# The attention lead-in: order of the first loads, and who writes the first q's high parts

### What does this kernel compute?

```python
def _L0_xattn_ref(values, keys, query, mask, W_out, b_out):   # H = 16 heads of D = 16, E = 256
    v, k, q = (a.reshape(b, l, H, D) for a in (values, keys, query))
    scores = jnp.einsum('bqhd,bkhd->bhqk', q, k)
    scores = jnp.where(mask == 0, jnp.float32(-1e+20), scores)
    attn = jax.nn.softmax(scores / jnp.float32(E ** 0.5), axis=3)
    out = jnp.einsum('bhqk,bkhd->bqhd', attn, v).reshape(b, l, e)
    return out @ W_out.T + b_out

x = x + _L0_xattn_ref(ctx_1024, ctx_1024, _layernorm(x), mask, W_out, b_out)
x = x + _L0_ffn_ref(_layernorm(x), ...)      # int8-quantised MLP, hidden 1024
x = x + _L1_xattn_ref(_layernorm(x), ...)    # autocorrelation in place of attention
x = x + _L1_ffn_ref(_layernorm(x), ...)      # one shared and eight routed experts, top 2
```

### What does the change do?

- SyncE issues the first mask second and the first ctx third; ident follows, and behind it bo_bc, which before came after the rest of X. Both count on s_ident, so the waits on s_ident go to 32, and those on s_x[2] to 64.
- The transposes of the first q stand directly behind those of the first k. Of the three loads of X's rest, the second and third now come after them.
- VectorE computes the first q's two high parts itself from X, scale and shift, in four operations of 128x256; GpSimd only subtracts for the low part. ScalarE still writes q_rows.
- GpSimd makes the two cast copies of ident later, after `set_live(0)`; `add_bias` no longer waits for s_x[2].

```diff
...
         s_PV = sem("values_weighted")
         s_ov = sem("oT_raw_ready")
         s_oTT = sem("o_back_in_psum")
-        s_rec = sem("row_rec_ready")
+        s_rec = sem("first_q_parts_then_row_rec_ready")
         s_on = sem("o_rows_ready")
         s_oTp = sem("o_transposed")
         s_oT = sem("oT_ready")
...
 
             (a0, a1), (b0, b1), (c0, c1) = GROUPS
             sp.dma_start(X[:, a0:a1, :], x_view[:, a0:a1, :]).then_inc(s_x[0], 16)
+            load_mask(0)
+            load_ctx(0)
             sp.dma_start(ident[:], d["ident"]).then_inc(s_ident, 16)
-            load_ctx(0)
-            load_mask(0)
+            sp.dma_start(bo_bc[:], d["L0_xattn_b_out"].rearrange("(a n) -> a n", a=1).to_broadcast([P, D])).then_inc(s_ident, 16)
             sp.dma_start(X[:, b0:b1, :], x_view[:, b0:b1, :]).then_inc(s_x[1], 16)
             load_mask(1)
             load_ctx(1)
...
 
             load_rows(0)
             turn_k(0)
+            turn_q(0)
             load_rows(1)
-            turn_q(0)
             load_rows(2)
-            sp.dma_start(bo_bc[:], d["L0_xattn_b_out"].rearrange("(a n) -> a n", a=1).to_broadcast([P, D])).then_inc(s_x[2], 16)
             sp.dma_start(woT[:], d["wo0T"].rearrange("(k p) e -> p k e", p=P)).then_inc(s_x[2], 16)
 
             w, mlp = g.cut, g.mlp
...
             pool.wait_ge(s_set, 4)
             for s in range(2):
                 pool.memset(k_split[s][:, :, :, 3, 0:2], SHIFT).then_inc(s_set, 1)
-            pool.wait_ge(s_ident, 16)
-            pool.tensor_copy(ident_b[:], ident[:]).then_inc(s_id, 1)
-            pool.tensor_copy(ident16[:], ident[:]).then_inc(s_id, 1)
 
             def split_k(b):
                 s = b % 2
...
                 s = b % 2
                 rows = q_rows[s][:].rearrange("p t (h e) -> p t h e", h=H)
                 pool.wait_ge(s_qn, b + 1)
+                if b == 0:
+                    pool.wait_ge(s_rec, 1)
+                    pool.tensor_tensor(q_split[s][:, :, :, 2, :], rows, q_split[s][:, :, :, 0, :], ALU.subtract).then_inc(s_q, 3)
+                    return
                 if b >= 2:
                     pool.wait_ge(s_rT, 2 * (b - 1))
                 pool.tensor_copy(q_split[s][:, :, :, 0, :], rows).then_inc(s_q, 1)
...
                 pool.tensor_copy(q_split[s][:, :, :, 1, :], q_split[s][:, :, :, 0, :]).then_inc(s_q, 1)
 
             def add_bias(b):
-                pool.wait_ge(s_x[2], 80)
                 for t in range(NQ):
                     ins = pool.tensor_tensor(X[:, NQ * b + t, :], X[:, NQ * b + t, :], bo_bc[:], ALU.add)
                 ins.then_inc(s_bias, 1)
...
             for B in PHASES:
                 if real(B + 2):
                     set_live(B + 2)
+                if B == -2:
+                    pool.wait_ge(s_ident, 32)
+                    pool.tensor_copy(ident_b[:], ident[:]).then_inc(s_id, 1)
+                    pool.tensor_copy(ident16[:], ident[:]).then_inc(s_id, 1)
                 if B >= 0:
                     cut_piece(pool, g.cut, 2 * (B + 1))
                 if real(B + 1):
...
 
         @block.tensor
         def _(pe):
-            pe.wait_ge(s_ident, 16)
+            pe.wait_ge(s_ident, 32)
             pe.wait_ge(s_id, 2)
             pe.wait_ge(s_set, 6)
 
...
                 if t == 0:
                     pe.wait_ge(s_oT, b + 1)
                     if b == 0:
-                        pe.wait_ge(s_x[2], 80)
+                        pe.wait_ge(s_x[2], 64)
                 for k in range(2):
                     ins = pe.matmul(last_bank(b, t)[:, t * D:(t + 1) * D], oT[:, t, k, :], woT[:, k, :], start=(k == 0), stop=(k == 1))
                 ins.then_inc(s_op, 1)
...
                     v.wait_ge(s_on, m)
                 out = last_bank(b, t).rearrange("p (h e) -> p h e", h=H)
                 v.reciprocal(row_rec[:], out[:, :, DH]).then_inc(s_rec, 1)
-                v.wait_ge(s_rec, m + 1)
+                v.wait_ge(s_rec, m + 2)
                 if b >= 1:
                     v.wait_ge(s_oTp, b)
                 v.tensor_tensor(o_rows[t][:].rearrange("p (h e) -> p h e", h=H), out[:, :, 0:DH],
...
             see_mask(0)
             see_rows_live(0)
             norm_end(0)
+            v.wait_ge(s_lv, 1)
+            for part in (0, 1):
+                for t in range(NQ):
+                    ins = v.tensor_scalar(q_split[0][:, t, :, part, :], X[:, t, :].rearrange("p (h e) -> p h e", h=H), live_scale[0][:, t:t + 1],
+                                          live_shift[0][:, t:t + 1], ALU.mult, ALU.add)
+            ins.then_inc(s_rec, 1)
             for B in PHASES:
                 for hp in range(HP):
                     if B == -1 and hp == 0:
...
                         measure(*GROUPS[1])
                         norm_begin(1)
                     if B == -1 and hp >= HP - MEASURED_IN:
-                        v.wait_ge(s_x[2], 80)
+                        v.wait_ge(s_x[2], 64)
                         lo, hi = GROUPS[2]
                         step = hp - (HP - MEASURED_IN)
                         measure(lo + (hi - lo) * step // MEASURED_IN, lo + (hi - lo) * (step + 1) // MEASURED_IN)
```

### What does the profiler show before the change?

One profiled execution on the slowest core, in us unless ns is written; L12 is line 12 of the kernel. 1 busy time (PEld: TensorE's weight loads), 2 busy tenths in 40 slices (PEclk: granted clock), 3 DMA queues, 4 the chain that ended last, 5 costly groups with the idle time before them and its releaser, 6 DMA issues. The chain is left out here.

```text
span 1154.0 us, 27858 instructions
## 1 busy us (share of the span) xinstructions
PE 1055.8 (91%) x10028; PEld 797.3 (69%) x10028; DVE 841.9 (73%) x2713; ACT 567.6 (49%) x1059; POOL 632.0 (55%) x710
## 2 busy tenths in 40 slices
PE   1599999999869798999999899999999999999996
PEld 0144444445436466876788788898989898989895
DVE  5989999998868996877688786646556656565653
ACT  1388877878747574554585323333333333333331
POOL 4877877877635795999620057712343434342333
PEclk9999999999979899998999899999999999999998
DMA  9768798887549404751639134359999999999995
GB/s 241 167 166 150 153 196 186 172 171 146 178 138 289 129 1 147 232 161 45 148 82 203 42 135 157 130 162 286 260 292 278 310 247 309 254 302 259 295 255 122
DMA packets 243916, 219.15 MB, mean 190 GB/s; under 512 B 157008, under 2 KB 227152, under 8 KB 231776
## 3 DMA queue, kind: packets, MB, share of 16 engines
q1 hardware_dynamic: 227248, 197.70, 63.2%
q0 software_dynamic: 13296, 16.92, 9.4%
q10 hardware_dynamic: 3264, 3.15, 0.8%
HBM read 132.46 MB, written 51.69 MB: 160 GB/s over the span
## 5 line engine op out<-in xcount | busy, mean ns | idle before, releaser
L2315 ACT ACTIVATE moe_hf<-banks,moe_b 128x256 f32<-128x256 f32 (+1 forms) x312 | 124.7, 451 | 252.1 <-PE banks L2367 251.2
L2285 POOL DMA_INDIRECT out_x<-moe_y,slot_owner x71 | 116.2, 1637 | 234.8 <-DVE moe_y L2590 136.9
L751 DVE CUSTOM_DVE_ANT_0 masked<-banks,mask_bias 128x256 f32<-128x256 f32 x512 | 185.9, 420 | 23.9 <-PE banks L573 20.1
L2387 PE MATMUL banks<-shared_w,moe_hT 128*128 128x256 f16 x1512 | 170.6, 273 | 0.6 <-DVE moe_hT L2447 0.6
L2387 PEld LDWEIGHTS banks<-shared_w,moe_hT 128*128 128x128 f16 x1512 | 147.6, 98 | 18.2 <-DVE moe_hT L2447 1.2
L483 ACT ACTIVATE probsT<-banks 128x1024 f32<-128x1024 f32 x128 | 130.7, 1021 | 52.0 <-PE banks L604 52.0
L2447 DVE TENSOR_TENSOR moe_hT<-moe_hf,moe_hT 128x512 f16<-128x512 f32 (+1 forms) x220 | 145.4, 661 | 7.6
L573 PE MATMUL banks<-kT,qT 48*128 48x256 f16 x512 | 92.4, 285 | 44.5 <-DMA qT<-q_split 23.6
L2445 DVE CAST moe_hT<-moe_hf 128x512 f16<-128x512 f32 (+1 forms) x220 | 93.0, 423 | 23.4 <-ACT moe_hf L2315 20.7
L2367 PE MATMUL banks<-moe_rT,moe_w 128*128 128x256 f16 x960 | 108.1, 273 | 1.6 <-DMA moe_b<-in_moe_b 1.6
L2387 PE MATMUL banks<-moe_w,moe_hT 128*128 128x256 f16 x960 | 108.1, 273 | 0.0
(11 more groups left out here) (381 smaller groups left out, 2069.9 us busy)
## 6 DMA issues: line engine op xcount, KB each, us to landing
moe_w<-moe_halves SPq DMA_DIRECT2D x40, 1024.0 KB, 6.0
shared_w<-moe_halves SPq DMA_DIRECT2D x38, 1024.0 KB, 5.3
moe_halves<-shared_w SPq DMA_DIRECT2D x16, 1024.0 KB, 7.3
slots_x<-empty_row SPq DMA_DIRECT2D x1, 9230.0 KB, 43.4
xn_lead<-in_L_ffn_Wfc SPq DMA_DIRECT2D x8, 1024.0 KB, 8.7
xnT_lead<-in_L_ffn_Wproj SPq DMA_DIRECT2D x8, 1024.0 KB, 8.9
moe_b<-in_L_ffn_bproj SPq DMA_DIRECT2D x39, 128.0 KB, 6.4
ctx_rows<-in_ctx SPq DMA_DIRECT2D x16, 256.0 KB, 3.0
```

The lines of the kernel that those rows point to most:

```text
L751: ins = v.tensor_tensor_reduce(masked[2 * j + t][:], psum_s[:, at:at + S], mask_bias[b % 2][:, t, :], 1.0 / SHIFT, -3e38, ALU.add, ALU.max ...
L2285: pool.indirect_dma_start(out=out_rows, out_offset=bass.IndirectOffsetOnAxis(ap=owner[:, s, t:t + 1], axis=0), in_=y[s % 2][:, t, :], in_o ...
L2315: ins = act.activation(hf[p][:, j, 0:width], src, ACT.Gelu_apprx_tanh, bias=bias[:, j:j + 1], scale=1.0 / WSCALE)
L2387: ins = pe.matmul(to, hT[p][:, x, j, t * P:(t + 1) * P], w2[buffer][:, w, j, :], start=(j == 0 and (w, x) == PARTS[0]), stop=(j == J - 1 a ...
```

### How long did it take before?

| what | value |
| --- | --- |
| median of 3 runs | 1153.98 us (1151.96 to 1157.16) |
| the profiled execution, own time | 1155.77 us |
| its span in the trace | 1154.0 us |
| PE busy | 1055.8 us, 91% of the span |
| DVE busy | 841.9 us, 73% |
| POOL busy | 632.0 us, 55% |
| ACT busy | 567.6 us, 49% |
| DMA | 219.15 MB, mean 190 GB/s |
| idle of PE before the first score matmul | 23.6 us |
| idle of ACT q_rows, released by POOL live_shift | 17.0 us |
| idle of POOL at L403, released by the load of woT | 12.5 us |

### What did the forecast say?

The prediction took the one DMA queue to bound the lead-in, then woT's landing to hold VectorE, leaving 0.2 to 0.7 us of the head start. The sum was 1153.98 - 0.7, about 1153.3 us, between 1149.8 and 1156.2 us.

### What happened to the run time?

Change in run time: -0.31%.

| | before | after |
| --- | --- | --- |
| median | 1152.09 us (1148.56 to 1157.16, 20 runs) | 1148.85 us (1146.10 to 1151.61, 20 runs) |
| ratio | 1 | 0.9969, 95% interval 0.9959 to 0.9978 |
| span of the profiled execution | 1154.0 us | 1147.7 us |
| first score matmul | 23.55 us | 19.24 us |
| VectorE begins with X's rest | 30.18 us | 27.60 us |

"X's rest" is the last 24 tiles of X. VectorE begins to measure them in the fourth step of phase -1, behind a wait for their loads and woT.

What follows compares the result with a forecast made beforehand.

Steps and rivals of the forecast that it cites:

- The DMA queue sets the pace, not the making of q: Lead-in: the one DMA queue bounds the start; the GpSimd work VectorE takes over, a second of it, is off the path.
- The first scores start 3 to 4.5 us earlier: Lead-in: with 1 MB of X no longer ahead of the q transposes, first scores start near 20 us, from 23.55.
- the two terms given for it: Lead-in, first scores: 0.63 us for issuing the load of X, 3.8 to 4.6 us for moving its 1.05 MB.
- The k transposes start later, as ctx lies behind the mask, and woT lands a microsecond later: Lead-in, strongest way to the other side: ctx behind 256 KB of mask, VectorE pays the microsecond in full, 1155.0 us.
- VectorE then waits for woT: Before X's rest: woT lands at 29.5 to 30 us, VectorE waits some 3 us and keeps 0.2 to 0.7.
- GpSimd loses its wait of 12.54 us, for nothing: GpSimd in the lead-in: the 12.54 us wait goes, but what it makes early enters the same full queue.
- The strongest way to a larger gain is that woT lands with the scores: VectorE's wait before X's rest: 3.5 us of the head start are kept, giving 1150.5 us, still within 0.5%.
- the mis-sized term: VectorE's wait before X's rest: 0.2 to 0.7 us kept, as woT was to land at 29.5 to 30 us.
- the start value: Time of the kernel before from which the prediction subtracted its gain: 1153.98 us.

### Why was the prediction wrong, and where it was right?

The main cause of the measured gain: VectorE, which sets the pace of the first scoring phase, gets to its measurement of the last 24 tiles of X 2.58 us earlier (27.60 against 30.18 us). It needs two things there, the first scores plus four steps of row maxima (6.6 us), and woT landed. Before the change both stood at 30.2 us. The change moves both. The first scores come 4.31 us earlier, as 1 MB of X no longer stands ahead of the first q's transposes. woT lands 2.6 us earlier; loading the bias bo_bc early does 1.8 us of that when it is the only edit, and moving the q transposes alone does 1.7, but the two don't add up. Either part alone gives less. With only the q transposes moved, VectorE got there 1.64 us earlier, held by woT; with everything but that move (the early loads and the changes on GpSimd and VectorE) it got there 0.26 us earlier, held by the scores. Issuing woT behind 2 MB of expert weights in the changed kernel moved that measurement 5.7 us later and made the kernel 5.0 us (2 to 8) longer, so a shift at this wait reaches the end, to within 3 us.

Step by step:

- "The DMA queue sets the pace, not the making of q": right. The q parts are ready at 12.78 us and SyncE comes to them at 14.55. With VectorE's four operations taken out again they were ready at 13.40, and VectorE still got to its measurement at 27.49 us.
- "The first scores start 3 to 4.5 us earlier": right, 4.31 us, though the two terms given for it, 0.63 and 3.8 to 4.6 us, add up to 4.5 to 5.2. The Trainium skill, "DMA: Bandwidth & Descriptors", section "Queues, rings and completion order", says that a DMA engine takes the descriptors of one ring in order. The traces fit that: with the 1 MB load directly ahead of the transposes the scores started at 23.38 to 23.95 us, without it at 19.00 to 19.58.
- "The k transposes start later, as ctx lies behind the mask, and woT lands a microsecond later": the first half came, 9.19 against 8.82 us, but they were issued by 14.50 in place of 14.80 us, and woT landed earlier.
- "VectorE then waits for woT": the mechanism was right, and the wait is in the trace. Its size was wrong, and this is the step that failed: woT was said to land at 29.5 to 30 us, since the bytes ahead of it are the same and the DMA engines are busy all the time. It landed at 27.6. So the wait was 1.74 us and not 3, and 2.58 us were kept and not 0.2 to 0.7. The share in which DMA engines are busy isn't a rate: at 1.03 they moved 208 GB/s with the transposes in the queue, at 1.04 they moved 363 GB/s with plain loads. Equal bytes and equal busy shares didn't mean an equal landing time.
- What placed woT: the load of bo_bc, 128 KB that are one row of 1 KB repeated for 128 partitions, stood between X and woT in a dip to 239 GB/s, beside 351 to 362. Moved to the start and nothing else, it let woT land at 28.4 us in place of 30.2 and the dip was gone; put back in the changed kernel, woT landed at 28.4 instead of 27.6, with a stretch of 173 GB/s where the changed kernel has 399. Moving the q transposes alone gave 28.5. Yet with the whole change and only the q transposes behind the second load of X again, woT still landed at 27.6: once the rest of the change was in, their place no longer moved it. What brought the last 0.8 us, from 28.4 with bo_bc early alone to 27.6, wasn't tried by itself; the first mask ahead of ctx and ident, and the changes on GpSimd and VectorE, are what is left.
- "GpSimd loses its wait of 12.54 us, for nothing": right as far as it was tested. With that wait back (12.18 us) and bo_bc late, the changed kernel had a ratio of 0.9968.
- "The strongest way to a larger gain is that woT lands with the scores": part of that way was taken. The range, from 1149.8 us, ended above the measured 1148.85, on two accounts: the mis-sized term, and that the kernel before measured 1152.09 over 20 runs where its first three gave 1153.98. From 1152.09, a gain of 2.58 us gives 1149.5, outside the range; from 1153.98 it gives 1151.4, inside. So of the miss of 4.4 us (1153.3 against 1148.85), 1.9 us is the start value, 1.9 us the wrong landing time of woT, and 0.7 us is open.

What stays open: the time went down by 3.6 us (2.5 to 4.7) by the ratio, and the wait explains 2.58, at the edge of that interval. A further effect of some tenths up to 2 us can't be excluded. The profile pair shows a growing difference: 2.7 us at phase 0, 3.5 at 300 us, 5.0 at the last transposed score matmul (318.9 against 313.9), 5.7 at the first expert matmul that reads the lead rows (593.3 against 587.6). Part of the growth goes with TensorE's granted clock, which is the same to the second decimal in both kernels up to 300 us and then not (the first line is before, the second after; the clock is the third figure from the right):

```profile
300.00:310.00 10.00, 7.99 (x88) 3.72 (x84) 8.52 (x23) 6.01 (x8) 5.81 (x6) 0.86 0.60 188
300.00:310.00 10.00, 8.15 (x104) 3.66 (x100) 8.80 (x27) 7.28 (x9) 2.85 (x4) 1.00 0.25 87
```

Up to 318.9 us the kernel before was granted the lower level, 1.2 GHz, twice (from about 307 and from about 317 us), the changed kernel up to 313.9 us once (from about 312 us). In both, TensorE had been busy for 195 of the 200 us from 90 to 290 us. Over whole executions the mean granted clock was 0.9824 in 35 of the kernel before and 0.9838 in the 20 of the changed kernel. By a straight line through the 35, 0.001 less goes with some 0.5 us more, so an estimate from these is that the clock goes with 0.7 us of the difference; whether the change has a part in that isn't shown. The kernel with only the q transposes moved, with less kept at the wait, has that expert matmul at 586.5 us. The parts run alone differ from the kernel before by less than their intervals; how the gain divides between them rests on their timelines. And why a repeated row of 128 KB comes with a slow queue, or why it costs less at the start, wasn't tried.

### What carries over to other kernels?

Where an engine waits for several things, write down the time of each, and move all that stand near the last one: here both stood at 30.2 us, all of the change but the order of the q transposes brought 0.3 us, that order alone 1.6, and both together 2.6. In one DMA queue, put the transfers that the next engine needs ahead of bulk loads that are needed later, and read the GB/s of each stretch, not the busy share, before reckoning when a load lands. A head start of an engine is worth what the next wait leaves of it: look for that wait first.

### What did the runs show of the hardware?

- Issuing two DMA transposes took SyncE 2.61 to 2.69 us with no load of X issued directly ahead, and 5.78 to 5.92 us behind a 1 MB load.
- In the stretch with transposes (14.5 to 19.5 us of the kernel after) the queue moved 208 GB/s (229 up to 18 us, before a gap), and with plain loads (20 to 27.5 us) 363 GB/s. The Trainium skill, "Advanced Engine Details and Errata", section "X-Bar Transpose (TRN2)", states that transpose DMAs are as fast as regular ones, with 350 to 400 GB/s expected. This case's trace doesn't agree for a stretch of two pairs of transposes of f16 rows inside SBUF, and the measurement decides.
- A 128 KB load that repeats one row of 1 KB came with a dip of the queue: 239 GB/s from 25.8 to 27.3 us in the kernel before, 191 from 25.5 to 27 with the q transposes moved alone, 173 from 25 to 26.5 in the changed kernel with that load late. In three kernels that had loaded it early, those places ran at 371 to 399 GB/s.
- The share in which DMA engines are busy did not follow the rate: 1.26 at 196 GB/s, 1.04 at 363, and 0.88 at 173.
